# A second recurrence written out without loops, with expert blocks spread over all 16 steps of a tile and a shorter cell scan

## What was changed

The loops of the second recurrence and of the experts go: all 256 steps are written out on every engine. A tile's blocks are spread over 16 steps instead of 15, beginning at step 17 instead of 16. The doubled inputs of a chunk are split on ScalarE (high half) and VectorE (low half) instead of GpSimd. The state is added to X once per chunk of 8 steps. The cell scan has four places per cell (64 elements) instead of five (80), and the copy of the cell to the next step's addends moves from VectorE to ScalarE, ahead of the GELUs. The high half of the experts' input moves from VectorE to ScalarE.

```diff
-LAST_UP = TS - 2
-MAX_BLOCKS = -(-(E + 1) * FC // (LAST_UP + 1))
+MAX_BLOCKS = -(-(E + 1) * FC // TS)
+FIRST_UP = TS + 1
+LAST_UP = T + TS
...
-        def blocks_of(s, nets):
-            blocks = [(p, m, f) for p, m in enumerate(nets) for f in range(FC)]
-            n = LAST_UP + 1
-            return blocks[s * len(blocks) // n:(s + 1) * len(blocks) // n] if 0 <= s < n else []
...
+        def blocks_at(t):
+            i, s = divmod(t - FIRST_UP, TS)
+            blocks = [(q, m, f) for j, q, m in NETS if j == i for f in range(FC)]
+            return blocks[s * len(blocks) // TS:(s + 1) * len(blocks) // TS]
...
 # TensorE
-            for s in range(TS):
-                step2(s, s)
-            def tile(t0, nets, parity):
-                for s in range(TS):
-                    step2(t0 + s, s)
-                    step3(t0 + s, s, nets, x3_parts[:, 1 - parity])
-            over_tiles(pe, tile)
+            for t in range(T):
+                step2(t)
+                if t >= FIRST_UP:
+                    step3(t)
+            for t in range(T, LAST_UP + 2):
+                step3(t)
...
 # ScalarE, step2
-                nc.scalar.activation(cell_gates, gates, ACT.Tanh, scale=UNSCALE / 4)
-                nc.scalar.activation(cell_add[:, :, 3], gates[:, 0], ACT.Tanh, scale=UNSCALE / 4).then_inc(gf_tanh, 1)
+                nc.scalar.activation(cell_add[:, :, 0::3], gates[:, 1, :, None].broadcast_to([P, K * B, 2]), ACT.Tanh,
+                                     scale=UNSCALE / 4)
+                nc.scalar.activation(cell_mul[:, :, 2], gates[:, 0], ACT.Tanh, scale=UNSCALE / 4).then_inc(fg_tanh, 1)
...
-                nc.scalar.activation(tcell[:, :], cells[:, :, 4], ACT.Tanh).then_inc(c_tanh, 1)
+                nc.scalar.activation(tcell[:, :], cells[:, :, 3], ACT.Tanh, scale=0.5).then_inc(c_tanh, 1)
+                nc.scalar.activation(cell_add[:, :, 1:3], cells[:, :, 3:4].broadcast_to([P, K * B, 2]), ACT.Identity)
+                if u == 0 and t >= CH:
+                    act.wait_ge(x3_added, t)
+                    x3_high(t - CH)
+                ahead = t - u + 2 * CH
+                if u == 3 and ahead < T:
+                    act.wait_ge(hidden_ready, min(T, ahead + CH))
+                    nc.scalar.activation(x_parts[:, c, 0], X[:, :, ahead * B:ahead * B + CC], ACT.Identity, scale=2.0)\
+                        .then_inc(x2_hi, CH)
...
 # VectorE, step2
-                nc.vector.tensor_copy(cell_add[:, :, 1:3], cells[:, :, 4:5].broadcast_to([P, K * B, 2]))
...
-                xs = X[:, :, bass.ds(t * B, B)]
-                nc.vector.scalar_tensor_tensor(xs, halves(h), 0.5, xs, ALU.mult, ALU.add).then_inc(x3_added, 1)
+                if u == CH - 1:
+                    xs = X[:, :, (t - u) * B:(t + 1) * B]
+                    nc.vector.scalar_tensor_tensor(xs, h32, 0.5, xs, ALU.mult, ALU.add).then_inc(x3_added, CH)
+                if u == 0 and t >= CH:
+                    x3_low(t - CH)
+                ahead = t - u + 2 * CH
+                if u == 4 and ahead < T:
+                    x2_low(ahead)
```

More of the change, by code:

```diff
@@ L148, in build @@
         fma_m, fma_ab = (temp(2 * K * B).rearrange("p (j s) -> p j s", s=2) for _ in range(2))
[L152 to L157, removed]
+        cell_mul, cell_add, cells = (stage[:, 0, n * 4 * K * B:(n + 1) * 4 * K * B].rearrange("p (j s) -> p j s", s=4)
+                                     for n in range(3))
+        fg_sum, o_sum = sb("fg_sum", [P, 2 * K, B]), sb("o_sum", [P, K, B])
         hs32, hs16 = temp(4 * K * B).rearrange("p (i j s) -> p i j s", i=2, s=2), sb("hs16", [P, K * B, 2], F16)
-        h32 = sb("h32", [P, 2, K * B])
+        h32 = stage[:, 1, 0:CH * K * B].rearrange("p (k n) -> p k n", k=K)
         zeros, eps, mark = sb("zeros", [P, T]), sb("eps", [P, 1]), sb("mark", [P, 8])
@@ L201, in build @@
             "x1_ready", "last_psum", "last_gates", "last_norm", "last_decay", "sgc_ready", "hidden_ready"))
[L203 to L205 removed]
+        x2_hi, x2_parts, x3_hi = sem("x2_hi"), sem("x2_parts"), sem("x3_hi")
+        fg_psum, o_psum, fg_tanh, o_tanh, c_tanh = (sem(n) for n in ("fg_psum", "o_psum", "fg_tanh", "o_tanh", "c_tanh"))
+        fg_ready, o_ready = sem("fg_ready"), sem("o_ready")
         c_ready = sem("c_ready")
@@ L291, in _ @@
         def _(pool):
[L293 to L319, removed]
             pool.wait_ge(wtok_ready, 1)
@@ L350, in build @@
         RZH = [[chunk_bank(2 * g + c) for g in range(3)] for c in range(2)]
-        GF, O = ([bank[n][:, 0:CH * gates * K * 2 * B].rearrange("p (t g h b) -> p t g h b", t=CH, h=2, b=B) for n in banks]
+        FG, O = ([bank[n][:, 0:CH * gates * K * 2 * B].rearrange("p (t g h b) -> p t g h b", t=CH, h=2, b=B) for n in banks]
                  for gates, banks in ((2, (2, 3)), (1, (4, 7))))
@@ L368, in gate_products, with finished_at, after, chunk_at @@
             return last
-        def blocks_of(s, nets):
-            blocks = [(p, m, f) for p, m in enumerate(nets) for f in range(FC)]
-            n = LAST_UP + 1
-            return blocks[s * len(blocks) // n:(s + 1) * len(blocks) // n] if 0 <= s < n else []
[L378 to L394, removed]
+        NETS = [(i, q, m) for q, (i, m) in enumerate((i, m) for i in range(N_TILES) for m in networks(i))]
+        def blocks_at(t):
+            i, s = divmod(t - FIRST_UP, TS)
+            blocks = [(q, m, f) for j, q, m in NETS if j == i for f in range(FC)]
+            return blocks[s * len(blocks) // TS:(s + 1) * len(blocks) // TS]
+        ups = lambda t: max(0, min(t, LAST_UP) - FIRST_UP + 1)
+        def finished_at(t):
+            return [(q, m) for q, m, f in blocks_at(t - 1) if f == FC - 1]
+        def after(engine, signal, count):
+            if count > 0:
+                engine.wait_ge(signal, count)
+        def chunk_at(t):
+            return t // CH % 2, t % CH
+        x3_of = lambda t: x3_parts[:, (t - FIRST_UP) // TS % 2]
         @block.tensor
@@ L500, in step2 @@
                 pe.wait_ge(s_hi_ready, t + 1)
-                low_weights(step_gf, 0, range(K))
-                low_weights(step_gf, 1, range(K))
+                low_weights(step_fg, 0, range(K))
+                low_weights(step_fg, 1, range(K))
                 low_weights(step_o, 2, range(1))
                 pe.wait_ge(s_lo_ready, t + 1)
-                high_weights(step_gf, 0)
-                high_weights(step_gf, 1).then_inc(gf_psum, 1)
+                high_weights(step_fg, 0)
+                high_weights(step_fg, 1).then_inc(fg_psum, 1)
                 low_weights(step_o, 2, range(1, K))
                 high_weights(step_o, 2).then_inc(o_psum, 1)
-                if 1 <= u <= 3 * K:
+                if 1 <= u <= 3 * K and t - u + CH < T:
                     if u == 1:
-                        pe.wait_ge(x2_parts, t + (2 * CH - u))
+                        pe.wait_ge(x2_parts, t - u + 2 * CH)
                     project2(c + 1, u - 1)
@@ L527, in up, with down @@
                 return last
-            def down(s, j, p, m, f, x):
-                acc = bank[5 + p % 2][:, 0:D]
+            def down(t, j, q, m, f, x):
+                acc = bank[5 + q % 2][:, 0:D]
                 for n, (part, w) in enumerate(((Gh, E2h), (Gh, E2l), (Gl, E2h))):
-                    last = nc.tensor.matmul(acc, part[:, s % 2, j, :], w[:, m, f * D:(f + 1) * D],
+                    last = nc.tensor.matmul(acc, part[:, t % 2, j, :], w[:, m, f * D:(f + 1) * D],
                                             start=f == 0 and n == 0, stop=False, skip_group_check=True)
@@ L542, in down, with step3 @@
                 return last
[L544 to L548, removed]
+            def step3(t):
+                blocks = blocks_at(t) if t <= LAST_UP else []
                 if blocks:
[L550 to L559, removed]
+                    if (t - FIRST_UP) % TS == 0:
+                        pe.wait_ge(x3_split, t - 1)
+                    after(pe, gelu_ready, ups(t) - 2)
+                    for j, (q, m, f) in enumerate(blocks):
+                        last = up(t, j, m, f, x3_of(t))
+                    last.then_inc(up_psum, 1)
+                if t > FIRST_UP:
+                    pe.wait_ge(gl_ready, ups(t - 1))
+                    for j, (q, m, f) in enumerate(blocks_at(t - 1)):
+                        last = down(t - 1, j, q, m, f, x3_of(t - 1))
+                    last.then_inc(down_done, 1)
             def routing_products():
@@ L572, in routing_products @@
                 last.then_inc(gate_psum, 1)
-            for s in range(TS):
-                step2(s, s)
-            def tile(t0, nets, parity):
-                for s in range(TS):
-                    step2(t0 + s, s)
-                    step3(t0 + s, s, nets, x3_parts[:, 1 - parity])
-            over_tiles(pe, tile)
-            for s in range(TS):
-                step3(T + s, s, networks(N_TILES - 1), x3_parts[:, (N_TILES - 1) % 2])
-                if s == 0:
+            for t in range(T):
```

(157 more changed lines are left out.)

75 lines of the change are left out of this document (19 added, 56 removed).

## The computation

```python
def step(carry, xp_t):                       # third layer, T = 256 steps
    c, h = carry
    f, o, g = jnp.split(xp_t + h @ Wr, 3, axis=-1)
    sf = jax.nn.sigmoid(f)
    c_new = c * sf + (1.0 - sf) * jnp.tanh(g)
    h_new = jax.nn.sigmoid(o) * jnp.tanh(c_new)
    return ((c_new, h_new), h_new)
...
for e in range(4):                           # fourth layer
    h = jax.nn.gelu(context_c @ ew1[e] + eb1[e], approximate=True)
    y = h @ ew2[e] + eb2[e]
    out = out + w_be[:, e][:, None, None] * mask[e][None, :, None] * y
shared = jax.nn.gelu(context_c @ sw1 + sb1, approximate=True) @ sw2 + sb2
```

## Where the time went without the edit

| quantity | value |
|---|---|
| median of 3 runs | 1299.46 us (1298.18 to 1300.92) |
| the profiled execution's own time | 1296.46 us |
| its span in the profile | 1294.4 us |
| mean granted TensorE clock | 0.744 |
| TensorE matmul busy | 1120.7 us (87%), 24262 instructions |
| VectorE busy | 1077.8 us (83%), 5533 |
| ScalarE busy | 608.3 us (47%), 2752 |
| GpSimd busy | 68.4 us (5%), 138 |
| chain that ended last, by engine | PE 70%, DVE 18%, issue 6%, ACT 5% |

### Profiler output for the unedited kernel

The page is one execution under the profiler, slowest core; times in us unless marked ns, Lnnn a source line. Parts: engine busy times, 40 slices in busy tenths (PEclk is TensorE's granted clock), DMA queues, the critical chain, the costliest instruction groups (busy, mean ns, idle before and its releaser), DMA issues.

```text
span 1294.4 us, 60359 instructions
## 1 busy us (share of the span) xinstructions
PE 1120.7 (87%) x24262; PEld 1012.3 (78%) x24262; DVE 1077.8 (83%) x5533; ACT 608.3 (47%) x2752; POOL 68.4 (5%) x138
## 2 busy tenths in 40 slices
PE   5888898888888888884699989999989999989974
PEld 5777787777777777773588878888878899879964
DVE  5688888888888888888888978888878888868879
ACT  3344444444444444433355545555545556545641
POOL 0000000000000000000000000000000000000026
PEclk8555555555555555555599989999989999989998
DMA  5110000000000000000000000000000000000002
GB/s 180 27 27 23 14 24 24 24 24 24 12 24 24 24 24 24 12 11 22 3 3 3 3 5 3 3 3 3 3 5 3 3 3 3 3 4 3 3 3 65
DMA packets 10096, 22.66 MB, mean 18 GB/s; under 512 B 1976, under 2 KB 4160, under 8 KB 9920
## 3 DMA queue, kind: packets, MB, share of 16 engines
q1 hardware_dynamic: 9920, 20.22, 5.3%
HBM read 18.12 MB, written 2.10 MB: 16 GB/s over the span
## 4 chain that ended last, share of the span: by engine, by line
PE 70%; DVE 18%; issue 6%; ACT 5%; DMA 1%; DVEq 0%; SPq 0%
PE bank L366 23%; PE bank L525 14%; PE bank L534 12%; PE bank L344 9%; PE bank L495 6%; PE bank L489 5%; DVE hs L787 4%; ACT pre L651 3%; DVE early L1079 1%; DVE X L1198 1%; DVE pre L798 1%; DVE cells L1036 1%; DVE rh_hi L904 1%; DVE X L920 1%; DVE pre L787 1%
## 5 line engine op out<-in xcount | busy, mean ns | idle before, releaser
L534 PE MATMUL bank<-Sh,early 128*128 128x256 f16 x1136 | 233.1, 277 | 27.8 <-DVE early L1079 27.7
L525 PE MATMUL bank<-early,Sh 128*128 128x128 f16 x2272 | 237.9, 224 | 3.9 <-DVE early L1015 3.8
L366 PE MATMUL bank<-hs,early 128*128 128x8 f16 x4096 | 187.2, 169 | 53.8 <-DVE hs L787 51.1
L366 PEld LDWEIGHTS bank<-hs,early 128*128 128x128 f16 x4096 | 149.2, 105 | 94.1 <-DVE hs L787 89.9
L525 PE MATMUL bank<-early,Sl 128*128 128x128 f16 x1136 | 209.7, 223 | 0.0
L525 PEld LDWEIGHTS bank<-early,Sh 128*128 128x128 f16 x2272 | 186.6, 100 | 5.6 <-DVE early L1015 4.2
L704 ACT ACTIVATE early<-bank,eb1s 128x128 f32<-128x128 f32 x568 | 170.2, 360 | 35.5 <-PE bank L525 32.0
L489 PE MATMUL bank<-h_parts,Sl 128*128 128x8 f16 x3072 | 152.3, 167 | 39.4 <-DVE h_parts L1049 30.9
L691 ACT ACTIVATE cell_buf<-gf_sum 128x32 f32<-128x32 f32 x256 | 66.8, 261 | 238.7 <-DVE gf_sum L1026 238.7
L489 PEld LDWEIGHTS bank<-h_parts,Sl 128*128 128x128 f16 x3072 | 122.5, 97 | 66.5 <-DVE h_parts L1049 46.8
L534 PE MATMUL bank<-Sl,early 128*128 128x256 f16 x568 | 157.0, 276 | 0.0
(11 more groups left out here) (155 smaller groups left out, 2416.7 us busy)
## 6 DMA issues: line engine op xcount, KB each, us to landing
stage<-in_split SPq DMA_DIRECT2D x32, 384.0 KB, 3.2
X<-in_xT SPq DMA_DIRECT2D x4, 512.0 KB, 9.0
out<-rows_last SPq DMA_DIRECT2D x16, 128.0 KB, 2.4
pre<-in_w SPq DMA_DIRECT2D x1, 768.0 KB, 4.2
pre<-in_c SPq DMA_DIRECT2D x1, 768.0 KB, 6.7
pre<-in_u SPq DMA_DIRECT2D x1, 768.0 KB, 8.2
early<-in_eb SPq DMA_DIRECT2D x1, 640.0 KB, 3.7
stage<-in_split SPq DMA_DIRECT2D x1, 256.0 KB, 3.2
```

Of the source, the lines that this page charges most:

```text
L366: last = nc.tensor.matmul(psum[:, m, :], w[:, gate, k, m * P:(m + 1) * P], a[:, k * B:(k + 1) * B], start=False, stop=False, skip_group_ch ...
L525: last = nc.tensor.matmul(out_, w[:, m, cols], x[:, h, k, :], start=k == 0 and n == 0, stop=k == K - 1 and n == 2)
L534: last = nc.tensor.matmul(acc, part[:, s % 2, j, :], w[:, m, f * D:(f + 1) * D], start=f == 0 and n == 0, stop=False, skip_group_check=True)
```

## On the chip

Faster: a run takes 2.3% less time than it did.

The changed kernel took 1269.33 us (median of 4 runs, 1268.66 to 1271.96) against 1299.37 us (4 runs, 1298.18 to 1300.92) for the kernel before: a ratio of 0.9772, with a 95% interval of 0.9754 to 0.9789, or 30.0 us less. So the two spans, 1294.4 and 1269.9 us, differ by only 24.5 us.

What follows compares the result with a forecast made beforehand. In the last 700 us TensorE was taken as nearly saturated, the state chain about as long, so only pauses could be won. Terms -16.5, -9, -5, -2 and +2 gave -30.5 us; 1270 us predicted, keeping a little back, range 1256 to 1286.

Steps and rivals of the forecast that it cites:

- the loops' term: At the boundaries between loop passes: each costs 5.5 us, three go in straight code, -16.5 us.
- Even spread: At tile ends: even blocks fill TensorE's 12.3 us wait for VectorE's low halves; some comes back through the state chain, -9 us.
- an even spread fills it: At a tile's end, the step without up-projection: even blocks fill TensorE's wait, 12.3 us in 14 tiles.
- Late start of the experts: At the experts' start and end: both come one step later, +2 us.
- Lighter VectorE: VectorE's scan, copy and adds: -5 us in the first 16 steps, where VectorE limits, and -2 us later.
- a fifth of its 325 ns: The scan on VectorE: it shrinks by a fifth of 325 ns, put at about 50 ns a step.
- TensorE hides most of them: Steps after the first 16: only the scan's 50 ns lie on the chain, mostly hidden by TensorE, -2 us.
- the rival of +48 us: Copy ahead of ScalarE's GELUs: all its 200 ns join the chain in 239 steps, 1317 us; slower overall had chance 0.06.

## Review

### Why the prediction came out near: one large term right, three misses that cancelled by luck

The forecast was 1270 us (1256 to 1286), faster; the kernel took 1269.33 us. That the total is so close is luck: only the loops' term came out near for the reason given. The main cause of the gain is the removal of the hardware loops: with only the three loops of the kernel before written out, the time fell from 1298.8 to 1278.2 us, 20.6 of the 30.0 us.

**Loops, forecast -16.5 us, measured -20.6 us.** The mechanism was right: the engines stop at the boundary between two passes, and with the loops written out no such stop is left. TensorE stopped for 2.56 and 3.01 us at two boundaries, where VectorE's stops of 3.35 and 3.22 us ended last, and for 2.86 and 2.70 us at the third. The size was taken from one boundary, 5.5 us times three. By tiles, the three boundaries cost 4.7, 5.4 and 6.3 us, and entries and exits of loops some 2.3 us more, which the forecast left out. Part of the price comes after the pause: the granted clock was 0.5 (1.2 GHz) in the 4 us stretches behind the third pause, and 18 matmuls took 1.92 us instead of 1.01. The clock was at 0.5 for 30.6 us of the steps with experts before, and for 6.8 us with the loops written out. The page "Runtime: NRT & Kernel Launch" of the Trainium skill, section "Instruction fetch mechanics", says that a taken branch to code outside the window being fetched makes the engine wait for a DMA fetch, and that straight code is streamed ahead. The trace fits this, though it doesn't show what the engines waited for: the DMA moved 8 to 10 GB/s in the 4 us of each pause against 0 to 6 GB/s in plain stretches as long, and the pauses went with the branches.

**Even spread, forecast -9 us, measured +2.6 us.** The failed step is "an even spread fills it": the forecast took TensorE's 12.3 us of waiting at tile ends as time to be won. With blocks put back into 15 of 16 steps in the changed kernel, thirteen waits of 9.3 us in all stood there, against eleven of 4.6 us, yet the 255 steps grew by 1.8 us only, and the whole kernel was faster, 1266.8 us. The state chain goes on at its own pace in a tile's light step, so TensorE's idling there is mostly not on the path. What the even spread costs lies behind the last state: 68.9 us from the last scan to the end, against 61.5 us with uneven blocks, in the profiled executions; in two near copies of the changed kernel with the same spread it was 65.7 and 66.8 us. The longer tail goes with a lower clock: its mean was 0.76 in the tail of 68.9 us, 0.82 and 0.83 in those of 65.7 and 66.8 us, and 0.87 in that of 61.5 us. There TensorE waits up to 3.3 us at a time for VectorE's routing work. Why the tail is so sensitive wasn't tested by itself.

**Late start of the experts and the place of their input's split, forecast +2 us, about -13 us together with the spread, as a remainder.** This was the missed gain: the forecast counted the later start only as a longer tail and put the split's new place at nothing. The kernel before with only its loops written out took 1278.2 us, and the changed kernel with only the copy put back on VectorE 1257.3 us. Of these 20.9 us the shorter scan is worth 7.9, if it is worth as much in both, and adds and inputs are worth nothing. That leaves 13.0 us for the experts' schedule, and the spread by itself gained none of it. The steps show a part: before, VectorE split the next experts' input in a tile's last step, between the new state and the next gates' sum, with a finished row behind it, and the sum started 0.38 us after its matmuls had ended. In tiles with 32 blocks the two last steps took 2.94 and 2.87 us, and 2.15 each in the changed kernel; in tiles with 40 blocks the pair went from 5.74 to 5.24 us. Late start and place of the split were not told apart. With the early start and VectorE's split put back the kernel took 1278.5 us, 9.2 us more, and 1282.4 us with uneven blocks as well; but these kernels also put the whole split on VectorE behind the state's add in the middle of each tile, where the kernel before had it in the wait for the cell's tanh, and that middle step alone grew from 2.15 to 2.80 us. So they don't confirm the 13.0 us.

**Lighter VectorE, forecast -5 and -2 us.** The shorter scan alone is worth 7.9 us: with 80 elements instead of 64 the changed kernel took 1277.2 us. The forecast wrote "a fifth of its 325 ns" as 50 ns, where a fifth is 65 ns, and the trace shows 36 ns. Its step "TensorE hides most of them" failed, since most of the scan's time came through to the end: 256 times the 33 ns that it grew by with 80 elements are 8.4 us. The first 16 steps gave 1.8 us in the trace, not 5. Adding the state to X once in eight steps gave nothing (1269.1 us with adds in every step), nor did taking the inputs off GpSimd (1268.8 us with them there). For the adds the wait of VectorE for the GELUs, 38.5 us in 135 waits of the changed kernel, offers a place in which they cost nothing; this was not tested by itself.

**The copy on ScalarE, forecast as the rival of +48 us, measured +12.0 us.** The mechanism named there was real, at a quarter of its price, and the sum held nothing for it. With the copy back on VectorE the kernel took 1257.3 us. In tiles with 32 blocks a step's chain in the changed kernel was scan, tanh, copy, GELUs, cast, gate sum, low half, sum, scan, without TensorE; without the copy the chain is TensorE's. It costs nothing in a plain step, where both take 2.15 us, and 0.1 us where a further operation stands in the row. The page "Perfetto Trace Analysis" of the Trainium skill, section "Optimizing Scalar/DVE Operations", says that work may be moved to ScalarE if VectorE is saturated. VectorE was busy for 83% and yet not saturated where it counts: at the copy's place it now waits 0.3 us in each step.

So the account is -20.6 for loops, -7.9 for the scan, -13.0 for the experts' schedule and +12.0 for the copy, -29.5 us beside -30.0 us measured. It closes because the 13.0 is what these same runs leave over, so the closing confirms nothing. Open are what the schedule's gain is made of and why the tail is so sensitive.

### What to carry to other kernels

Where engines take their operations in program order, as here, follow one step's chain from scan to scan and ask of each moved operation what stands behind it in its new queue; busy shares and an engine's total idle time did not tell. Here an operation put before others that the next step needs cost more than the same operation in a gap of a fuller engine. And a loop with a long body cost here, at each boundary between passes, the pause and the slow matmuls behind it, so measure its price as the distance of like pieces across the boundary, at every boundary, entries and exits included. When a run puts an old order back, compare it step by step with the kernel it is meant to restore: an operation in a new place can cost as much as what is being measured.

### What the runs showed of the hardware

At one pass boundary TensorE stopped in the middle of a row of matmuls that waited for nothing: a stop of 2.86 us, and 16 state matmuls later another of 2.70 us, before the last two of a group of eight. At the two others VectorE's own stop ended later than TensorE's, 3.35 us against 2.56 and 3.22 us against 3.01.

The first recurrence took the same time at either level of the clock: the first 560 us had a granted clock of 0.52 in the trace of the changed kernel and of 1.00 in that with uneven blocks, and the second recurrence's first scan started at 596.7 and 596.6 us.

TensorE's clock fell to 0.5 in the tail also where no loop was near. The changed kernel, from 1201 us (columns as above):

```profile
1201.00:1205.00 4.00, 3.49 (x45) 3.14 (x45) 3.60 (x18) 3.10 (x10) 0.00 (x0) 1.00 0.00 0
1205.00:1209.00 4.00, 1.17 (x6) 0.87 (x7) 2.60 (x12) 0.43 (x1) 0.00 (x0) 0.69 0.00 0
1209.00:1213.00 4.00, 3.45 (x39) 2.62 (x37) 0.89 (x6) 1.44 (x2) 0.00 (x0) 0.50 0.00 0
```

```profile
1206.50:1223.60 17.10, 12.92 (x98) 10.03 (x98) 7.03 (x33) 4.49 (x12) 0.00 (x0) 0.50 0.01 1
```

TensorE was busy for 1.17 of 4 us while VectorE made the routing sums, and the 17.1 us from 1206.5 us on ran at 1.2 GHz. With uneven blocks the clock was low for a shorter time, and full again 16 us after the last scan:

```profile
1210.70:1214.70 4.00, 0.92 (x6) 0.74 (x7) 1.52 (x8) 2.98 (x7) 0.00 (x0) 0.56 0.00 0
1214.70:1218.70 4.00, 4.00 (x35) 3.56 (x33) 2.36 (x12) 0.89 (x3) 0.00 (x0) 0.59 0.02 4
1218.70:1222.70 4.00, 3.95 (x51) 3.41 (x49) 1.95 (x6) 1.16 (x5) 1.18 (x3) 1.00 0.00 0
```
